# Attention maxima taken in another order of query tiles, wide ones beside wide scores

### What is the reference?

```python
attn = jnp.einsum('bhtd,bhsd->bhts', q, k) * hs ** (-0.5)
rows = jnp.arange(T)[:, None]
causal_mask = jnp.arange(T)[None, :] <= rows
...
full_attn = jnp.where(full_mask, full_attn, NEG)
sm = jax.nn.softmax(full_attn, axis=-1)
sm_causal = jnp.where(causal_mask, sm[..., :T], 0.0)
...
causal_x = jnp.einsum('bhts,bhsd->bhtd', sm_causal, v)
```

### Which lines change?

The list of maximum units is put in another order. Count, widths and work of the units stay; so do the positions at which they are taken.

```diff
-MAX_UNITS = [(t, half, h) for t in range(NC) for half in range(t // HB + 1) for h in range(GH)]
+MAX_TILES = ((6, 1), (5, 1), (4, 1), (3, 0), (2, 0), (1, 0), (0, 0), (4, 0), (5, 0), (6, 0), (7, 0))
+MAX_UNITS = [(7, 1, 2), (7, 1, 3)] + [(t, half, h) for t, half in MAX_TILES for h in range(GH)] + [(7, 1, 0), (7, 1, 1)]
```

### Where does the old version spend its time?

How to read it: one execution, slowest core, us unless ns; L and a number is a source line. 1 busy time by engine, 2 the same in 40 slices (tenths; PEclk the granted TensorE clock), 3 DMA queues, 4 the chain that set the end, 5 groups by cost and what they waited for, 6 DMA issues and landing times. The chain is left out here.

```text
span 1684.2 us, 35966 instructions
## 1 busy us (share of the span) xinstructions
PE 1451.5 (86%) x12996; PEld 881.1 (52%) x12996; DVE 1127.6 (67%) x2653; ACT 703.4 (42%) x949; POOL 438.1 (26%) x733
## 2 busy tenths in 40 slices
PE   6784999999999788499999999999968864697797
PEld 4442566666666444234434333434327762597697
DVE  4997455555556699688878778778737755465467
ACT  2221333333223155436556556556644423425314
POOL 2544000000000145412322321322323441607402
PEclk8997999999999899669999999999988986799899
DMA  5000000000000145421211111120012226211203
GB/s 171 1 1 0 1 0 0 0 0 0 0 0 1 33 150 163 109 37 21 40 22 20 31 31 21 23 38 2 3 57 95 94 63 156 61 46 51 51 4 53
DMA packets 91966, 69.44 MB, mean 41 GB/s; under 512 B 50080, under 2 KB 72480, under 8 KB 91552
## 3 DMA queue, kind: packets, MB, share of 16 engines
q1 hardware_dynamic: 90656, 66.94, 16.0%
q10 hardware_dynamic: 1152, 0.39, 0.1%
HBM read 43.79 MB, written 23.13 MB: 40 GB/s over the span
## 5 line engine op out<-in xcount | busy, mean ns | idle before, releaser
L1286 DVE TENSOR_REDUCE MP<-PS 128x1 f32<-128x512 f32 (+3 forms) x768 | 383.3, 551 | 103.6 <-PE PS L1427 64.1
L1403 ACT ACTIVATE PT<-PS 128x1024 f32<-128x1024 f32 (+3 forms) x384 | 290.5, 811 | 162.2 <-PE PS L1473 161.4
L1423 PE MATMUL PS<-KS,QS 96*128 96x512 bf16 (+3 forms) x768 | 242.0, 349 | 26.8 <-DMA KS<-qk_parts 21.0
L1473 PE MATMUL PS<-QS,KS 99*128 99x512 bf16 (+3 forms) x768 | 190.7, 332 | 13.2 <-issue 6.9
L1371 POOL TENSOR_SCALAR_AFFINE_SELECT PT<-PT 128x256 f32<-128x256 f32 x256 | 102.1, 407 | 369.1 <-ACT PT L1403 367.4
L735 ACT ACTIVATE SG<-PS 128x1024 f32<-128x1024 f32 x72 | 73.7, 1023 | 259.3 <-PE PS L778 259.2
L1423 PEld LDWEIGHTS PS<-KS,QS 96*128 96x128 bf16 x768 | 71.5, 99 | 204.1 <-DVE MP L1286 111.6
L683 DVE TENSOR_TENSOR HH<-PS,SG 128x1024 f32<-128x1024 f32 x72 | 88.1, 1224 | 132.5 <-PE PS L784 132.4
L1450 PE MATMUL PS<-PT,VG 128*32 128x512 f32 (+3 forms) x1536 | 165.0, 501 | 5.9 <-POOL PT L1371 5.6
L767 PEld LDWEIGHTS PS<-WD,HH 128*128 128x128 f32 x1152 | 138.7, 192 | 30.6 <-issue 30.6
L767 PE MATMUL PS<-WD,HH 128*128 128x128 f32 x1152 | 138.9, 275 | 0.0
(11 more groups left out here) (307 smaller groups left out, 2427.5 us busy)
## 6 DMA issues: line engine op xcount, KB each, us to landing
future_v<-VF SPq DMA_DIRECT2D x8, 1024.0 KB, 4.3
VF<-future_v SPq DMA_DIRECT2D x8, 1024.0 KB, 5.6
qk_parts<-PARTS SPq DMA_DIRECT2D x24, 256.0 KB, 2.8
QS<-qk_parts SPq DMA_DIRECT2D x96, 64.0 KB
KS<-qk_parts SPq DMA_DIRECT2D x96, 64.0 KB
XR<-ht_mid SPq DMA_DIRECT2D x8, 512.0 KB, 19.0
h<-H SPq DMA_DIRECT2D x8, 256.0 KB, 2.4
H<-h SPq DMA_DIRECT2D x8, 256.0 KB, 3.0
```

What stands on the lines that cost most here:

```text
L1286: nc.vector.reduce_max(c.MP[:, t, half, h:h + 1], c.PS[:, max_bank(u), 0:w], X_AXIS).then_inc(max_taken, 1)
L1403: nc.scalar.activation(c.PT[:, u % 2, p, :, 0:w], c.PS[:, 2 * p:2 * p + 2, 0:w], ACT.Exp).then_inc(exp_done, 1)
L1423: last = nc.tensor.matmul(c.PS[:, bank, 0:w], c.QS[0:KM, slot, h, t * P:(t + 1) * P], c.KS[0:KM, slot, h, 512 * half:512 * half + w], star ...
L1473: mm = nc.tensor.matmul(c.PS[:, h, 0:w], c.KS[0:KA, g, h, s * P:(s + 1) * P], c.QS[0:KA, g, h, first:first + w], start=True, stop=True)
```

### How fast was the old version?

| what | value |
|---|---|
| time, median of 3 | 1686.31 us (1681.12 to 1694.56) |
| profiled execution, its own time | 1686.09 us |
| its span | 1684.2 us |
| PE (TensorE) busy | 1451.5 us, 86% |
| DVE (VectorE) busy | 1127.6 us, 67% |
| ACT (ScalarE) busy | 703.4 us, 42% |
| POOL (GpSimd) busy | 438.1 us, 26% |
| maxima on DVE, line 1286 | 383.3 us busy, 103.6 us idle before |
| attention's stretch, 740 to 1245 us | PE 479.9 us busy, DVE 372.5, ACT 309.7, clock 0.98 |

### What happened to the run time?

Run time stayed within half a per cent, up by 0.48%.

| what | before | after |
|---|---|---|
| median, first set (9 runs each) | 1688.87 us | 1698.64 us |
| ratio, first set | | 1.0048, 95% interval 1.0027 to 1.0069 |
| median, second set (23 and 12 runs) | 1687.34 us | 1691.78 us |
| ratio, second set | | 1.0024, 95% interval 1.0005 to 1.0042 |
| profiled execution, its span | 1684.2 us | 1698.9 us |

By the ratios the change makes the kernel slower by 0.2 to 0.5%, 4 to 8 us. A ratio here isn't the ratio of the two medians; those differ by 9.8 us in the first set and 4.4 us in the second. In the two profiled executions the way from the first exponential of the attention to the last is 503.6 us before and 513.3 us after. Of the 14.7 us between the spans the rest lies before and behind that way, where nothing was changed but the order of the first maxima.

The account below looks back on a forecast made before the run. Attention was taken as bound by TensorE and VectorE in turn. Per group, 0.9 and 0.2 us gained against 0.3, 0.6 and 0.2 lost gave nothing, 0 us over 16 groups: 1686 us, range 1670 to 1705 us.

Parts of the forecast that it names:

- Units 2 and 3: Attention units 2 and 3: lose ten blocks of maxima and about 1.3 us of reductions; 0.9 us a group gained.
- Units 0 and 1: Attention units 0 and 1: about 0.3 us more reductions where VectorE is full; 0.3 us a group lost.
- Units 4 to 8: Attention units 4 to 8: 14 more blocks of maxima, TensorE and VectorE both near their limit; 0.6 us a group lost.
- Units 9 and 10: Attention units 9 and 10, where VectorE is slack: four more blocks of maxima; 0.2 us a group lost.
- Unit 11 with the tail: Last attention unit and tail: sheds ten blocks, but is a serial chain, so little comes back; 0.2 us a group gained.
- The forecast's other side: Work leaving narrow units paid in full, nothing returned: 1.3 us a group, 21 us, 1707 us; slower by over 1%: 0.17.

### Why was the prediction wrong?

The main cause of the outcome: the new order puts two 512-wide maximum units right behind the 48th, where VectorE reduces them between the maximum that gives the shift and the negated shift. TensorE needs their banks for the next maximum units, and everything behind them in its fixed order, the second scores of unit 9 above all, waits. In the traces this costs 0.44 us in each of 13 groups, 5.7 us, about as much as the whole loss; the other three of the 16 groups don't show it. With only those two reductions cut from 512 to 128 columns, and TensorE's work untouched, the kernel took 1686.0 us beside 1691.8 us for the change and 1687.3 us for the kernel before.

The other shifts of the change nearly cancel. With the short reductions an early group (one of six whose unit 9 took 2.37 us before) was 30.82 us against 30.68 before, and a middle group (one of seven whose unit 9 took 2.70 us) 30.92 against 31.01. They aren't small one by one: a group gained 0.39 us in units 0 to 7 and 0.11 in unit 10, and lost 0.32 in unit 8 and in unit 9 0.30 in the early and 0.07 in the middle groups, with the two reductions short. Added up over the groups in which they recur, all gains and losses together come to a loss of 5 to 6 us, an estimate from the unit lengths of the traces, within the 4 to 8 us measured.

The prediction was no change, 1686 us, as a sum of small gains and losses of a group that cancel. Its terms, one after the other, against the windows of a middle group (a block is 128 columns of maxima for one head):

- Units 2 and 3: 0.9 us gained was the forecast. They gained 0.56 us (4.32 to 3.76), all of it in unit 3 (2.43 to 1.86 us). The direction was right, the size too large: TensorE had been busy for 4.20 of the 4.32 us, and the ten blocks that leave, at 0.053 us each by the 0.32 us that six of them cost in unit 8, are 0.53 us. VectorE's 1.3 us less of reductions gave little or nothing beyond that.
- Units 0 and 1: 0.3 us lost, measured 0.23.
- Units 4 to 8: 0.6 us lost, measured 0.27. Units 4 to 7 changed by less than 0.1 us together, though eight of the 14 added blocks are theirs; unit 8 alone lost 0.32, with six. VectorE's 2.48 us for four wide reductions fit beside TensorE's 2.84 us a unit.
- Units 9 and 10: 0.2 us lost. This is the step that failed. They lost 0.40 us in the middle groups and 0.63 in the early ones (4.38 to 5.01, from the windows of units 9 and 10). The prediction counted four blocks of columns there, and charged the shift's reduction to unit 8. That the two reductions ahead of the negated shift would be 512 wide stood in the table of widths; their place in the order got no price. It costs 0.44 us, by the run in which only these two were short, and without it the middle group would have been 0.09 us shorter than before.
- Unit 11 with the tail: 0.2 us gained, measured nothing, 3.77 to 3.78 us, though the reason given was right. The ten blocks that left it had run in time that nothing else used. The chain after the change, in a middle group:

```profile
1069.17 0.77 POOL L1372 TENSOR_SCALAR_AFFINE_SELECT PT<-PT 128x256 f32<-128x256 f32 x2 [0.59 <-ACT PT L1404]
...
1069.99 0.43 PE L1451 MATMUL PS<-PT,VG 128*32 128x128 f32 x8 [0.39 <-POOL PT L1372]
...
1070.56 0.58 ACT L1395 COPY OF<-PS 128x512 f32<-128x512 f32 x1 [1.27 <-PE PS L1451]
1070.67 0.49 DVE L1287 TENSOR_REDUCE MP<-PS 128x1 f32<-128x128 f32 x2 [1.26 <-PE PS L1428]
...
1071.19 0.65 PE L1460 MATMUL PS<-IDENT,OF 128*128 128x128 f32 x4 [0.44 <-ACT OF L1395]
...
1071.68 0.60 PE L1474 MATMUL PS<-QS,KS 99*128 99x512 bf16 x2
...
1072.40 1.02 ACT L1404 ACTIVATE PT<-PS 128x1024 f32<-128x1024 f32 x1 [1.26 <-PE PS L1474]
```

Mask, values, the copy of the sums, their transposes, the scores of the next group, its first exponential: each starts when the one ahead is done, and the maxima run in the gaps. VectorE stands idle for 1.26 us within it.

By size alone two other terms missed by more in a middle group than that of units 9 and 10, which missed by 0.20 us there and by 0.43 us in an early group: the gain of units 2 and 3 was 0.34 us too large and the loss of units 4 to 8 0.33 us too large. These two missed in opposite directions. That the sum would have come out near nothing without the wide reductions is in part luck.

The forecast's other side, that work moved out of narrow units is paid in full and returns nothing, was half true. It holds for the ten blocks of unit 11: they returned nothing, and the six blocks put into unit 8 cost 0.32 us. It does not hold for unit 3, whose blocks came back in full. With the kernel changed only beside units 8 to 11, where both the wide reductions and this bad trade act, the time was 9 us over that of the kernel before. With narrow units put first there and the two wide ones moved to the end of unit 11, it was 3 us over: in the traces 0.32 us a group came back in unit 8, from the trade, and 0.12 to 0.26 us in unit 9. So the wide reductions' price isn't fixed: it was 0.44 us in the whole change and less here. Changed only beside units 0 to 7, the kernel took the same time within 0.3%.

### What carries over to other kernels?

Where one engine's instructions are in a fixed order, a wide piece of filler work can cost more for its place than for its size: look for what stands behind it in the consumer's queue when a serial chain passes (here maximum, transpose, negation), and put the narrowest pieces there. Matching wide work with wide work helps only where the narrow units are limited by the work itself; a unit that is held by a chain, as unit 11 is here, has room for wide filler free of charge, and filler taken from it can have to be paid elsewhere. The place shows only unit by unit: unit 9 lost 0.74 us in an early group that lost 0.58, and the busy totals of the page moved by less than 0.5%.

### What did the runs show of the hardware?

- An elementwise maximum of two 128x32 float32 tiles in SBUF on VectorE takes 0.19 to 0.21 us, but 0.39 to 0.45 us when a GpSimd mask of 0.41 us has begun just ahead of it. With the new widths beside units 0 to 7 alone, in one early group, VectorE's operation began 0.03 us after the mask (824.00 and 823.97) and ended at 824.45, 0.07 us after the mask's end. Two in the same group of the kernel before that had begun ahead of the mask kept their 0.19 and 0.21 us. The Trainium skill, in "SBUF — State Buffer", section "SBUF: two separate sides", says that VectorE, with two SBUF inputs, and GpSimd, reading SBUF, share a pair of ports that the first to start holds for its whole instruction. The trace agrees in that the VectorE operation ended only behind the mask, though by less than the 0.20 us that it takes alone. That this is the cause of the longer operation was not tried by a run of its own.
- Which of the two begins first hangs on time shifts of a tenth of a microsecond. Before the change 8 of 32 such operations were lengthened, with the change 15, and likewise 15 when only the widths beside units 0 to 7 were new. There unit 9 was 0.30 us longer in the early groups, which took back most of the 0.38 us that units 0 to 7 had saved. In the whole change this collision and the extra columns of unit 9 do not add in the early groups: with the two reductions short unit 9 took 2.67 us, just as with the collision alone (2.67) and with the columns alone (2.68).
- A block of 128 columns of maxima costs 0.05 us in some units and nothing in others: six more in unit 8 took 0.32 us and two fewer in unit 10 gave 0.11 us, but eight more in units 4 to 7 left these at 11.1 to 11.2 us, though TensorE was shown busy nearly throughout, and ten fewer in unit 11 left it at 3.78 us. The granted clock was 1.00, the level of 2.4 GHz, in all windows shown.
